# Third expert layer of a graph and mixture-of-experts kernel: stationary weights, summed in PSUM, routing weights spread over partitions by a selector matmul

**Profile.** The page is one execution under the profiler, slowest core; times in us unless marked ns, Lnnn a source line. Parts: engine busy times, 40 slices in busy tenths (PEclk is TensorE's granted clock), DMA queues, the critical chain, the costliest instruction groups (busy, mean ns, idle before and its releaser), DMA issues.

```text
span 869.1 us, 14048 instructions
## 1 busy us (share of the span) xinstructions
PE 780.4 (90%) x4518; PEld 699.2 (80%) x4518; DVE 522.5 (60%) x1148; ACT 424.9 (49%) x690; POOL 497.3 (57%) x492
## 2 busy tenths in 40 slices
PE   2645999856699999999999999999999999999996
PEld 1543777646579888999989998999899989987995
DVE  6987677746645565556655664666465655554453
ACT  3425333324645446555555455555555555454552
POOL 4116777603777777777677777777767766300000
PEclk9975999957799999999999999999999999999998
DMA  9917566627443335333433334333533333100000
GB/s 220 380 27 207 173 182 182 208 82 229 137 137 102 104 111 159 101 113 111 128 115 109 109 116 144 108 103 101 154 112 107 107 105 107 57 1 22 2 1 21
DMA packets 53564, 104.10 MB, mean 120 GB/s; under 512 B 13819, under 2 KB 36827, under 8 KB 53336
## 3 DMA queue, kind: packets, MB, share of 16 engines
q0 software_dynamic: 22624, 61.96, 24.7%
q1 hardware_dynamic: 29895, 36.20, 13.4%
q10 hardware_dynamic: 1008, 5.51, 1.9%
HBM read 87.55 MB, written 19.29 MB: 123 GB/s over the span
## 4 chain that ended last, share of the span: by engine, by line
PE 78%; DVE 8%; POOL 6%; issue 4%; DMA 2%; ACT 1%; SPq 0%; DVEq 0%; ACTq 0%; PEldq 0%
PE bank L1314 10%; POOL G L436 6%; PE bank L1418 6%; PE bank L1419 6%; PE bank L1420 6%; PE bank L1386 5%; PE bank L1400 5%; PE bank L1387 5%; PE bank L1388 5%; PE bank L1406 5%; PE bank L1401 5%; PE bank L1292 2%; PE bank L1501 2%; PE bank L1293 2%; PE bank L1294 2%
## 5 line engine op out<-in xcount | busy, mean ns | idle before, releaser
L436 POOL DMA_INDIRECT G<-table_d,win x448 | 474.8, 1060 | 200.9 <-issue 137.6
L594 ACT ACTIVATE t<-bank,bnbi,bnsc 128x448 f32<-128x448 f32 x224 | 156.1, 722 | 161.2 <-PE bank L1388 81.4
L1039 DVE TENSOR_TENSOR h<-t,h 128x896 fp32r<-128x896 f32 x112 | 121.7, 1092 | 178.6 <-ACT h L604 177.8
L604 ACT ACTIVATE h<-t 128x896 fp32r<-128x896 f32 x112 | 105.7, 950 | 68.0 <-PE bank L1420 67.8
L1418 PE MATMUL bank<-whi,h 128*112 128x256 f32 x448 | 128.8, 288 | 3.8 <-DVE acc L1137 3.8
L1419 PE MATMUL bank<-wlo,h 128*112 128x256 f32 x448 | 127.6, 285 | 0.0
L1420 PE MATMUL bank<-whi,h 128*112 128x256 f32 x448 | 127.5, 285 | 0.0
L1314 PE MATMUL bank<-G,oh 128*112 128x512 f16 x448 | 115.3, 402 | 4.6 <-DMA G<-table_d,win 4.1
L1314 PEld LDWEIGHTS bank<-G,oh 128*112 128x112 f16 x448 | 100.6, 283 | 8.5 <-issue 6.6
L1386 PE MATMUL bank<-x2T,whi 128*128 128x448 f32 x224 | 89.9, 401 | 0.9 <-DVE x2T L1073 0.9
L1137 DVE SCALAR_TENSOR_TENSOR acc<-bank,wn,acc 112x256 f32<-112x256 f32 x196 | 81.6, 475 | 7.0 <-PE bank L1420 7.0
(11 more groups left out here) (224 smaller groups left out, 1296.3 us busy)
## 6 DMA issues: line engine op xcount, KB each, us to landing
G<-table_d,win POOLq DMA_INDIRECT x448
xnT_d<-xT SPq DMA_DIRECT2D x28, 224.0 KB, 2.2
xg<-xnT_d SPq DMA_DIRECT2D x7, 896.0 KB, 5.3
wraw<-wffn_in ACTq DMA_DIRECT2D x7, 768.0 KB, 5.7
x_all<-x_in SPq DMA_DIRECT2D x4, 784.0 KB, 13.3
self_d<-xn SPq DMA_DIRECT2D x4, 784.0 KB, 13.3
xc_d<-x_in SPq DMA_DIRECT2D x1, 3136.0 KB, 20.3
bs<-xc_d SPq DMA_DIRECT2D x28, 112.0 KB, 2.1
```

The source lines that it names most:

```text
L436: pool.indirect_dma_start(G[:, u, s, :], None, table_d, bass.IndirectOffsetOnAxis(ap=win[:, t, u * US + s, 0:1], axis=0),).then_inc(S[f"ga ...
L594: act.activation(buf[:, c, :], banks[c][:, 0:GN], ACT.Relu, bias=bnbi[:, l, e, c:c + 1], scale=bnsc[:, l, e, c:c + 1]).then_inc(S[name + " ...
L1039: dve.tensor_tensor(hi[:, 1, :, :], buf[:, :, :], hi[:, 0, :, :].bitcast(f32), ALU.subtract)\
```

**Timings so far.**

- median of 3 runs: 870.55 us (867.6 to 873.66)
- profiled execution: 870.84 us, span 869.1 us, mean granted clock 0.949
- busy share of the span: TensorE 90%, VectorE 60%, GpSimd 57%, ScalarE 49%
- chain that ended last: TensorE 78%, VectorE 8%, GpSimd 6%, issue 4%
- L1418, L1419, L1420 (layer 3): 448 matmuls each, 128x256
- L1137 (`add_expert`) on VectorE: 196 of 475 ns, 81.6 us (28 more for the first expert)
- L594 (ReLU, scale and bias) on ScalarE: 224 of 722 ns
- L1314 (aggregation) on TensorE: 448 matmuls, 128x512, 8 to a unit

**Reference program.**

```python
x = x + gnn(layernorm(x)) + mix(layernorm(x))
w = softmax(layernorm(x) @ Wr + br)                     # one weight for each row and expert
h = relu(bn(einsum('bfd,edh->bfeh', layernorm(x), W1) + b1))
h = relu(bn(einsum('bfeh,ehk->bfek', h, W2) + b2))
y = einsum('bfeh,ehd->bfed', h, Wo) + bo
x = x + einsum('bfed,fe->bfd', y, w)
```

**Patch.** Layer 3 now holds weights stationary and streams 448 rows, so that its result has output columns on partitions; all eight experts of a group are summed in the same two PSUM banks (`start=False`), behind a matmul that puts the bias there. The routing weight must therefore be multiplied in before layer 3: four transposes turn the weights into rows, one matmul per expert with a one-hot `pick` column broadcast to 128 columns spreads a row over all partitions (`select`), ScalarE copies it to `wb` (`spread`), and VectorE multiplies `t2` by it (`weigh`). For experts 2 to 7 `select` writes the bank that layer 2 of the same expert uses next. At the end of a group the sum is copied to SBUF (`y_out`), transposed back (`out_transpose`, eight per group) and added to the held residual (`hold`, `out_add`), during the next group. `add_expert`, `acc` and the former bias matmuls are gone. The first group is taken out of the loop.

```diff
--- before.py
+++ after.py
...
+        def sel_of(e):
+            return YP[1 - e] if e < 2 else H2P[0]
+        def out_count(g):
+            return (g + 1) * 8 + (0 if isinstance(g, int) and g == NG - 1 else 4)
+        def out_of(g, t):
+            return B[t][:P, 0:D] if isinstance(g, int) and g == NG - 1 else MP
...
+            ov = out_d.rearrange("(g t p) d -> g p t d", t=TG, p=P)
+            def store(g):
+                sp.wait_ge(S["mp_free"], out_count(g) + TG)
+                settle(sp)
+                sp.dma_start(ov[ds(g, 1)].rearrange("g p t d -> p (g t) d"), xb[:, :, :]).then_inc(S["out_sent"], 16)
...
             def expert_high(l, g, e):
                 name, buf, hi = (("l1", t1, h1), ("l2", t2, h2))[l]
                 m = g * EXP + e
-                after(act, name + "_act", m * 2 + 2)
                 if l:
-                    after(act, "y_ps", m * TG)
+                    after(act, "l2_mul", m + 1)
+                    after(act, "l3_done", m)
+                else:
+                    after(act, name + "_act", m * 2 + 2)
                 act.activation(hi[:, 0, :, :], buf[:, :, :], ACT.Copy).then_inc(S[name + "_hi"], 1)
...
+            def y_out(g):
+                act.wait_ge(S["l3_done"], (g + 1) * EXP)
+                if not isinstance(g, int) or g:
+                    act.wait_ge(S["mp_ps"], out_count(g - 1) + TG)
+                act.activation(ysb[:, 0, :], YP[0][:, 0:GN], ACT.Copy).then_inc(S["y_evac"], 1)
             def load_weights(e):
                 act.dma_start(wraw[:, e, :, :, :], wffn_d[:, e, :, :, :]).then_inc(S[f"w_in{e}"], 16)
+            def spread(g, e):
+                m = g * EXP + e
+                act.wait_ge(S["sel_ps"], m + 1)
+                after(act, "l2_mul", m)
+                act.activation(wb[:, :], sel_of(e)[:, 0:GN], ACT.Copy).then_inc(S["wb_in"], 1)
...
@@ -675,14 +722,20 @@
             def group(g, prepare, ahead):
                 q = g + 1
+                if not isinstance(g, int) or g:
+                    y_out(g - 1)
                 if prepare:
                     agg_high(q, 0)
                     mlp(q)
+                spread(g, 0)
                 expert_relu(0, g, 1)
                 expert_relu(1, g, 0, prepare)
                 expert_high(0, g, 1)
                 expert_high(1, g, 0)
+                spread(g, 1)
                 for e in range(1, EXP - 1):
+                    if e > 1:
+                        spread(g, e)
                     if prepare and e in (1, 3, 5):
                         agg_low(q * TG + (e // 2 + 1))
                     expert_relu(0, g, e + 1)
@@ -705,6 +758,7 @@
                 if prepare:
                     norm(q, 3)
                     x2_high(q, 2)
+                spread(g, EXP - 1)
                 if ahead:
                     agg_low(q * TG + TG)
                 expert_relu(1, g, EXP - 1)
@@ -716,10 +770,12 @@
                     expert_high(0, q, 0)
                     softmax(q)
...
             def residual(q, t):
                 dve.wait_ge(S["mp_ps"], q * 8 + (t + 1))
+                if t == 0:
+                    after(dve, "held", q)
...
             def router_weights(q):
                 dve.wait_ge(S["r_sum"], q * 2 + 2)
-                after(dve, "y_used", q * (EXP * TG))
+                after(dve, "mt_ps", mt_count(q - 1, W_AT) + 1)
                 dve.tensor_tensor(wn[:, :, :], lg2[:, :, :], bc_in(sm[:, :], EXP), ALU.mult).then_inc(S["w_ready"], 1)
             def w_transposed(g, last):
                 dve.wait_ge(S["mt_ps"], mt_count(g, W_AT - last) + 1)
-                dve.tensor_copy(wT[:, :], MT[0:TG * EXP, 0:P]).then_inc(S["mt_lo"], 1)
-            def add_bias(g, t):
-                dve.wait_ge(S["mp_ps"], g * 8 + (t + 5))
-                dve.tensor_tensor(xb[:, t, :], MP, x1[:, t, :], ALU.add).then_inc(S["mp_free"], 1)
-            def add_expert(g, e):
-                for t in range(TG):
-                    i = g * (EXP * TG) + (e * TG + t)
-                    if t % 2 == 0:
-                        after(dve, "y_ps", i + 2)
-                    if e == 0:
-                        dve.wait_ge(S["mp_free"], g * 8 + (t + 5))
-                        dve.wait_ge(S["w_ready"], g + 1)
-                        after(dve, "out_sent", g * 16)
-                    else:
-                        dve.wait_ge(S["y_used"], i - 3)
-                    dve.scalar_tensor_tensor(out=acc[:, t, :], in0=YP[t], scalar=wn[:, t, e:e + 1],
-                                             in1=xb[:, t, :] if e == 0 else acc[:, t, :],
-                                             op0=ALU.mult, op1=ALU.add).then_inc(S["y_used"], 1)
+                after(dve, "sel_ps", g * EXP)
+                dve.wait_ge(S["rows_zero"], 1)
+                rows = YP[0][0:EXP, 0:GN]
+                dve.tensor_copy(wrow[0:EXP, :], rows).then_inc(S["rows_hi"], 1)
+                dve.wait_ge(S["rows_hi"], g + 1)
+                dve.tensor_tensor(wrow[32:32 + EXP, :], rows, wrow[0:EXP, :].bitcast(f32), ALU.subtract)
+                dve.tensor_copy(wrow[64:64 + EXP, :], rows).then_inc(S["mt_lo"], 1)
+            def y_out(g):
+                dve.wait_ge(S["l3_done"], (g + 1) * EXP)
+                if not isinstance(g, int) or g:
+                    dve.wait_ge(S["mp_ps"], out_count(g - 1) + TG)
+                dve.tensor_copy(ysb[:, 1, :], YP[1][:, 0:GN]).then_inc(S["y_evac"], 1)
+            def out_add(g, t):
+                dve.wait_ge(S["mp_ps"], out_count(g) + (t + 1))
+                if t == 0:
+                    dve.wait_ge(S["held"], g + 1)
+                dve.tensor_tensor(xb[:, t, :], out_of(g, t), xb[:, t, :], ALU.add).then_inc(S["mp_free"], 1)
+            def hold(g):
+                after(dve, "out_sent", g * 16)
+                dve.tensor_copy(xb[:, :, :], x1[:, :, :]).then_inc(S["held"], 1)
+            def weigh(g, e):
+                m = g * EXP + e
+                after(dve, "l2_act", m * 2 + 2)
+                dve.wait_ge(S["wb_in"], m + 1)
+                dve.tensor_tensor(t2[:, :, :], t2[:, :, :], bc_out(wb[:, :], 2), ALU.mult)\
+                    .then_inc(S["l2_mul"], 1)
...
@@ -1173,21 +1250,29 @@
             def group(g, prepare, ahead):
                 q = g + 1
+                sent = not isinstance(g, int) or g > 0
+                if sent:
+                    y_out(g - 1)
                 if prepare:
                     agg_cut(q, 0)
                 w_transposed(g, int(not prepare))
+                if sent:
+                    out_add(g - 1, 0)
                 if prepare:
                     mlp(q)
-                add_bias(g, 0)
+                if sent:
+                    out_add(g - 1, 1)
                 if prepare:
                     one_hot(q * TG + 1, 1)
-                add_bias(g, 1)
                 cut_low("l1", g, 1)
+                if sent:
+                    out_add(g - 1, 2)
+                    out_add(g - 1, 3)
+                else:
+                    dve.sem_inc(S["mp_free"], TG)
+                weigh(g, 0)
                 cut_low("l2", g, 0)
                 for e in range(1, EXP - 1):
-                    if e == 1:
-                        add_bias(g, 2)
                     if prepare and e < 5:
                         one_hot(q * TG + (e + 3) // 2, (e + 1) % 2)
                     if ahead and e >= 5:
@@ -1196,22 +1281,22 @@
                         scales(q, NORM_AT[e])
                     if prepare and e in (1, 3, 5):
                         agg_add(q, e // 2 + 1)
-                    if e == 1:
-                        add_bias(g, 3)
                     if prepare and e == 6:
                         residual(q, 3)
                     if prepare and e == 6:
                         x2_cut(q, 0)
                     cut_low("l1", g, e + 1)
+                    if e == 1:
+                        hold(g)
                     if prepare and e in (1, 2, 4):
                         residual(q, e // 2)
                     if prepare and e == 6:
                         scales(q, 3)
                         x2_cut(q, 1)
+                    weigh(g, e)
                     cut_low("l2", g, e)
                     if prepare and e in (1, 3, 5):
                         agg_cut(q, e // 2 + 1)
-                    add_expert(g, e - 1)
                 if prepare:
                     x2_cut(q, 2)
                 if ahead:
@@ -1219,19 +1304,21 @@
                     one_hot(q * TG + (TG + 1), 0)
                 if prepare:
                     x2_cut(q, 3)
+                weigh(g, EXP - 1)
                 cut_low("l2", g, EXP - 1)
-                add_expert(g, EXP - 2)
                 if prepare:
                     cut_low("l1", q, 0)
                     softmax(q)
-                add_expert(g, EXP - 1)
-                if prepare:
                     router_weights(q)
...
+            y_out(NG - 1)
+            for t in range(TG):
+                out_add(NG - 1, t)
...
```

(158 more changed lines are left out.)

4 lines of the change are left out of this document (removed).

**Outcome.** The kernel now needs 5.6% more time.

The changed kernel takes 919.67 us (median of 4, 916.96 to 921.44), the kernel before 869.08 us beside it: ratio 1.0559, 95% interval 1.0524 to 1.0594. It is slower by 50.6 us. Its profiled execution took 919.82 us, with a span of 918.1 us and a mean granted clock of 0.954.

A forecast was written before the change was run, and what follows sets the result against it. The prediction took TensorE, busy for the whole window at full granted clock, to bound the kernel. TensorE's work summed to about zero and new waits to 34 us net, giving 904 us, with a range of 873 to 928 us.

The forecast's parts named there:

- 34 us of new waits: Whole kernel: net new waits of TensorE taken as 34 us, from some 35 to 45 us over seven groups, plus tail.
- the sum of about zero: TensorE's own work: savings in layer 3 and old bias matmuls against added selectors and transposes sum to about zero.
- 17 us for layer 3: Layer 3: 2.76 us an expert becomes 2.46 us, which saves 17 us over 56 experts.
- 6 us for the old bias: Bias: 28 old matmuls of 0.305 us each become 14 of 0.205 us, 6 us saved.
- 11.5 us for 56 selectors: Spreading the routing weights: 56 added selector matmuls at 0.205 us each cost TensorE 11.5 us.
- 11 us for transposes: TensorE: 56 transposes back and 21 more of the routing weights, at 0.14 us each, add 11 us.
- The waits in the middle groups: Groups other than the last: aggregation and projection fill most gaps, leaving 3 to 5 us of TensorE waits a group.
- 2.5 us at a group's start: Start of a group: transposes and additions take turns on one bank, so TensorE waits 2.5 us.
- the three experts that it named: Groups other than the last: residual, hold and norm lengthen the chain for experts 1, 2 and 6.
- the few that the first group gives back: First group: gives back a few us of the new waits; no exact size stated.
- The last group: Last group: TensorE has only 5.1 us of work during a 6.2 us chain, so waits 1.1 us an expert.
- the tail: End of the kernel: the tail adds 2 us to the new waits.

**Why the kernel became slower, and the prediction right in direction but too low in size.**

The prediction was 904 us with a range of 873 to 928 us, for an unchanged sum of TensorE's work and 34 us of new waits. The kernel took 919.67 us against 869.08 us: inside the range, but 50.6 us slower and not 34. The waits are the main cause; the clock, which the prediction left out, cost some 12 us more.

**The main cause.** TensorE was full before: 360 of 360 us busy between 340 and 700 us, no wait on its list. The change puts the routing weight ahead of layer 3, and so lengthens the chain that leads from one expert's layer 2 to the next one's by VectorE's multiply (1.09 us) and ScalarE's copy of the spread weight out of the bank that the next layer 2 needs (0.53 us). TensorE then waits: 2.2 us ahead of layer 2 of expert 7 and 1.1 us ahead of that of expert 2 in each middle group. From 243 us to the end TensorE idled for 43.4 us, against 11.3 us before the change. With the copy and its wait left out for experts 2 to 7, and all selectors kept, the kernel took 894.64 us instead of 919.67; with only the multiply left out, 892.74 us; with copy, those selectors and multiply left out, 864.07 us, which is 0.9917 (0.9887 to 0.9946) of the kernel before. So the new layer 3 with its sum in PSUM, even with two of eight selectors and copies in each group, is a small gain, and the multiply with the other six selectors and copies costs about 56 us on top of it. The copy that the long wait is for stands behind a high part, a norm and the high part of x2 on ScalarE, which come between the multiply's end (516.22 us) and the copy's start (517.84 us). Multiply and copy use the one buffer `wb`, so the copy could not have run earlier than 516.22 us. Whether a second buffer, or another order on ScalarE, would remove most of this wait was not tested.

**TensorE's own work: the sum of about zero held, by terms that were off on both sides.** The prediction took 17 us for layer 3, 6 us for the old bias, 11.5 us for 56 selectors and 11 us for transposes. The starts in the two traces give about 22 us saved in layer 3 (22.9 us a group before, 96 matmuls of 0.206 us after). An old bias matmul is two instructions in the trace, 56 in all, so 0.61 us and not 0.305 us each; its going and the cheaper new one save 13.5 us. The selectors cost 27 us, 0.48 us each, because their 40 rows stand among matmuls of 128 rows: with 128 rows in the selector, the same instruction follows its neighbour by 0.20 us, and the kernel took 911.04 us. The transposes cost 8.5 us. 22 and 13.5 against 27 and 8.5 is again nothing.

**The waits in the middle groups were sized well.** The prediction counted 3 to 5 us a group for experts 1, 2 and 6 and the chain behind them, and 2.5 us at a group's start. The trace has 2.2 and 1.1 us ahead of layer 2, 1.45 us where a transpose back waits for an addition that stands behind a cut of layer 1, and 0.6 us ahead of the bias: 5.3 us. Of the three experts that it named, the waits came behind 1 and 6, not behind 2. Over the whole kernel the 34 us also fit: TensorE's idle time after 243 us grew by 32 us, or 35 us by the distances between starts. That is partly luck, as the prediction's own terms (six groups of 3 to 5 us, six starts of 2.5 us, seven waits of 1.1 us in the last group) add up to about 41 to 53 us before the few that the first group gives back, where it wrote 35 to 45 and then took 34.

**The step that was missing: the granted clock.** The sum priced every matmul at full clock. The kernel before had no stretch at half clock between 241 and 790 us. In the changed kernel one begins 0.2 to 1.3 us behind the long wait for expert 7 in four of the six groups that have it: behind the wait that ended at 518.47 us, eight matmuls of layer 2 ran at 0.37 us where 0.21 us is the full-clock price. Two more, at 628.6 and 727.6 us, begin right behind the 24 router matmuls of 8 columns. From 243 us to the end the trace has 34.1 us at half clock, 10.8 us before the change; half of the difference, about 12 us, is lost work, 2 us of it in each middle group. In "TensorE: Matmul & The Clock Gate", HAM oscillation, the Trainium skill tells of loops in which each wait for data throttles TensorE and the next stretch starts cold. The traces agree only in part: full clock returned after 3.4 us behind each of those four waits, two waits of the same 2.0 to 2.1 us had none right behind them, and with the 128-row selector four waits of 1.5 to 1.9 us between 400 and 715 us had none right behind them either. With the copies, their selectors and the multiply left out there is no long wait in the middle, and three stretches still begin, 0.3 to 1.5 us behind the router matmuls. So the size of this term is measured, but that the waits alone set it is not shown. The prediction had 34 us net of waits; with these 12 the sum is 46. Of the 49 us of span, 32 to 35 are idle time, 12 the clock, and 3 lie before 243 us.

**The last group was wrong in kind.** The prediction had TensorE wait 1.1 us an expert there. The trace has hardly any such wait: the copy took 0.53 us and not 0.7, and the dear selectors filled the time. In their place stand single waits, up to 3.3 us where transposes and additions take turns on one bank, 2.7 us ahead of layer 2 of expert 7 and 2.3 us ahead of the last layer 3. From the last MLP to the end the kernel lost 19 us, 3 to 4 of them to the clock, where the prediction's terms for the last group's waits, its start and the tail make about 12. With the 128-row selector, which takes less of TensorE's time, the waits of 0.4 us an expert did appear, and the kernel went only to 911.04 us.

**Why taking waits out did not bring back what they cost.** GpSimd's gathers stood close behind TensorE. With the copy out a middle group took 95.3 us, and GpSimd's gathers and pauses filled 359.5 of the 360 us between 340 and 700 us. With 42 selectors out as well it again took 95.3 us, and there TensorE waited 11.2 us for gathers, which it had not done at all in the changed kernel. The gather's mean was 1.05 us in both runs without the multiply, 1.13 to 1.18 us in the four runs of the changed kernel with it. One more operation of the same kind in each expert of the kernel before took the mean from 1.07 to 1.11 us. The timeline of the changed kernel shows the overlap itself: a gather that begins while VectorE does such an operation (the multiply L1215, the cut L1102) is long.

```profile
515.14 1.08 DVE L1215 TENSOR_TENSOR t<-t,wb 128x896 f32<-128x896 f32 x1
515.37 1.68 POOL L465 DMA_INDIRECT G<-table_d,win  x1 [0.30 <-issue]
...
517.24 1.09 DVE L1102 TENSOR_TENSOR h<-t,h 128x896 fp32r<-128x896 f32 x1 [1.01 <-ACT h L637]
517.36 1.80 POOL L465 DMA_INDIRECT G<-table_d,win  x1 [0.30 <-issue]
```

Between 250 and 740 us of that trace, the 134 gathers that began while VectorE was idle took 0.96 us each, none over 0.97; the 98 that began during a float32 operation of 128x896 with both inputs in SBUF took 1.44 us on average, 78 of them over 1.1 us; the other 89 took 1.06 us. All eight traces show the same split: 0.96 us with VectorE idle, and means of 1.23 to 1.55 us for those that began during such an operation. The Trainium skill says in "SBUF — State Buffer", Who interferes with whom, that a VectorE instruction with two inputs in SBUF contends with a GpSimd instruction that reads SBUF. The multiply has two such inputs, the old additions had one of their inputs in PSUM, and the traces agree, by the numbers above.

**What to carry to other kernels.**

On an engine that has no idle time, price a change by the chains that it lengthens between the engine's own steps, and place the last link (here the copy out of a shared bank) before you count the work saved. Try to give a small matmul the row count of its neighbours, by rows of zeros if need be: a selector of 40 rows among matmuls of 128 rows cost 0.48 us, one of 128 rows started 0.20 us behind its neighbour. Allow for stretches at half clock where new waits of 2 us appear; here four of six such waits had one behind them. Look at which engine stands just behind the bottleneck, as it takes what you free, and at which operations on a third engine make it slower.

**What the runs showed of the hardware that I had not expected.**

- A 40-row matmul among matmuls of 128 rows costs time on both sides: 0.29 us ahead of the selector and 0.40 us behind it, against 0.20 us between matmuls of 128 rows. Transposes of 112 rows in the same place cost nothing extra (0.19 us for two).
- A wait of only 2 us on TensorE was followed by 3.4 us at half clock in four of six groups; other such stretches began behind 24 router matmuls of 8 columns, with no wait.
- GpSimd's gather has a median of 0.96 us in every run; its mean between 340 and 700 us moves from 1.05 to 1.18 us by single gathers of 1.2 to 2.0 us. A gather that begins while VectorE is idle takes 0.96 us; one that begins during a 128x896 float32 operation with two SBUF inputs takes 1.23 to 1.55 us on average.
